# Two graph layers on eight cores: one pool of PSUM banks, grouped outer products, v's bias on VectorE, and a new order

## The edit

PSUM becomes one tensor of 8 banks, and TensorE's list names, for each step, the bank or banks that it writes; the step waits for whoever had them last. The three outer products of a graph become one step on three banks, issued one behind the other. v's bias, until now a product on TensorE with a row of shares, is added by VectorE while it copies v out of PSUM, where ScalarE copied it before. The small constants of layer 1 are prepared on GpSimd but for a first reduction. The floor of the exponent (`wlog`) is a reduction over two rows, one of which holds the constant. The query and key biases travel with the first block of x. The loads come in another order, and so do the steps of all engines (their lists are not shown, but for TensorE's beginning).

```diff
-        ("warm", 8), ("warm", 9), ("warm", 10), ("warm", 11), ("qk", 0), ("qk", 1), ("qk", 2), ("qk", 3), ("qk", 4),
-        ("qk", 5), ("v", 0), ("s", 0), ("qk", 6), ("qk", 7), ("v", 1), ("qk", 8), ("s", 1), ("qk", 9), ("qk", 10),
+        ("warm", 6, 7), ("warm", 7, 7), ("warm", 8, 7), ("warm", 9, 7), ("qk", 0, 0), ("qk", 1, 1), ("qk", 2, 2),
+        ("qk", 3, 3), ("qk", 4, 4), ("qk", 5, 5), ("qk", 6, 6), ("s", 0, 0, 1), ("s", 1, 2, 3), ("v", 0, 7),
...
-        t_bank = [psum(f"t_bank{i}", [P, 512]) for i in range(2)]
-        p_bank = [psum(f"p_bank{i}", [P, 512]) for i in range(2)]
-        scores = psum("scores", [P, 2, 512])
-        context0 = psum("context0", [P, 512])
-        context1 = psum("context1", [P, 512])
+        banks = psum("banks", [P, 8, 512])
...
+            sp.dma_start(qk_stage[:, 0], wqk[0]).then_inc(s_qk_in[0], 16)
             load_xT(0)
-            for j in range(PAIRS):
-                sp.dma_start(qk_stage[:, j], wqk[j]).then_inc(s_qk_in[j], 16)
-                if j == 0:
-                    sp.dma_start(bias_qk[:], bqk).then_inc(s_bqk, 16)
-            sp.dma_start(bias_v, bv).then_inc(s_bv, 16)
+            sp.dma_start(qk_stage[:, 1], wqk[1]).then_inc(s_qk_in[1], 16)
+            sp.dma_start(adj_in[:], adjn).then_inc(s_adj, 16)
+            sp.dma_start(qk_stage[:, 2], wqk[2]).then_inc(s_qk_in[2], 16)
+            load_xT(1)
             sp.dma_start(stage["v"], wts[0]).then_inc(s_w["v"], 16)
...
+            tenant = {}
+
+            def take(name, k, own):
+
+                for at, b in enumerate(own):
+                    if b in tenant:
+                        before, kb, place = tenant[b]
+                        if before == "wb":
+                            if not_seen(s_e, THIRDS * kb + place + 1):
+                                te.wait_ge(s_e, THIRDS * kb + place + 1)
+                        else:
+                            if not_seen(freed[before], kb + 1):
+                                te.wait_ge(freed[before], kb + 1)
...
+                    tenant[b] = (name, k, at)
+                return banks[:, own[0], :]
...
                 elif name == "v":
...
-                    te.matmul(dst[:, 0:D], row_share[:], v_rows[:], start=True, stop=False)
                     project(dst[:, 0:D], lambda a, kt: xT[:, k // GROUP % 2, a, kt, cols],
-                            lambda b, kt: w["v"][:, b, kt, :], begun=True).then_inc(pe["v"], 1)
+                            lambda b, kt: w["v"][:, b, kt, :]).then_inc(pe["v"], 1)
...
                 elif name == "wb":
...
-                    te.matmul(dst[:, 0:QUARTER * P], qwT[own, g % 2, 0, :], w_rows[own, g % 2].rearrange("p t i -> p (t i)"),
-                              start=True, stop=True).then_inc(pe["wb"], 1)
+                    if not_seen(s_rows, k + 1):
+                        te.wait_ge(s_rows, k + 1)
+                    take(name, k, own)
+                    for r in range(THIRDS):
+                        part = slice(BLOCK * r, BLOCK * r + THIRD_ROWS)
+                        last = te.matmul(banks[:, own[r], 0:QUARTER * P], qwT[part, k % 2, 0, :],
+                                         w_rows[part, k % 2].rearrange("p t i -> p (t i)"), start=True, stop=True)
+                    last.then_inc(pe["wb"], 1)
...
+                elif name == "vout":
...
+                    dve.tensor_tensor(v[:, k % V_PLACES, :], banks[:, banks_of("v", k)[0], 0:D], bias_v[:],
+                                      ALU.add).then_inc(s_v, 1)
...
                 elif name == "wlog":
...
-                    dve.tensor_scalar(wlog[:], sda[:, 0, :], -EXP_ROOM, None, ALU.max).then_inc(s_wlog, 1)
+                    dve.tensor_reduce(wlog[:], sda[:, 0:3:2, :].rearrange("p a h -> p h a"), AX_X,
+                                      ALU.max).then_inc(s_wlog, 1)
...
+                elif name == "consts":
...
+                    pool.tensor_scalar(sd_shift[:, 0, :], sd_shift[:, 0, :], -EXP_ROOM, 0.0, ALU.add,
+                                       ALU.max).then_inc(s_shift, 1)
...
+                    pool.tensor_scalar(sd_shift[:, 1, :], sd_shift[:, 0, :], -1.0, None, ALU.mult).then_inc(s_shift, 1)
...
+                    pool.tensor_scalar(prod[:, :, :, HD1], sd_shift[:], 1.0, None, ALU.mult).then_inc(s_shift, 1)
+                    pool.tensor_scalar(bias_1, bias_1, -1.0, None, ALU.add).then_inc(s_shift, 1)
```

More of the change, by code:

```diff
@@ L83 @@
+        ("sumsT", 7, 5),
     ],
     "ACT": [
[L85 to L104, removed]
@@ L105 @@
-        ("gatet", 6), ("elu", 5), ("sumsTo", 6), ("sumsTo", 7), ("elu", 6), ("out", 4), ("elu", 7), ("out", 5),
-        ("gatet", 7), ("out", 6),
+        ("whi", 0), ("whi", 1), ("xhi", 0), ("xhi", 1), ("whi", 2), ("whi", 3), ("neg", 0), ("xhi", 2), ("whi", 4),
+        ("qkout", 0), ("whi", 5), ("qkout", 1), ("xhi", 3), ("qkout", 2), ("whi", 6), ("qkout", 3), ("qkout", 4),
+        ("qkout", 5), ("qkout", 6), ("whi", 7), ("exp", 0), ("exp", 1), ("whi", 8), ("qkout", 7), ("xhi", 4),
+        ("qkout", 8), ("qkout", 9), ("pTo", 0), ("pTo", 1), ("qkout", 10), ("pTo", 2), ("qkout", 11), ("chi", 0),
@@ new lines @@
+        ("pTo", 3), ("xhi", 5), ("xhi", 6), ("chi", 1), ("exp", 2), ("whi", 9), ("exp", 3), ("qkout", 12), ("x1", 0),
+        ("qkout", 13), ("neg", 1), ("qkout", 14), ("pTo", 4), ("qkout", 15), ("x1hi", 0), ("qkout", 16), ("pTo", 5),
+        ("xhi", 7), ("pTo", 6), ("qkout", 17), ("x1", 1), ("hout", 0), ("x1hi", 1), ("hcopy", 0), ("pTo", 7),
+        ("chi", 2), ("exp", 4), ("hout", 1), ("qkout", 18), ("chi", 3), ("qkout", 19), ("pqw", 0), ("pTo", 8),
+        ("qwhi", 0), ("exp", 5), ("hcopy", 1), ("x1", 2), ("qkout", 20), ("qwTo", 0), ("pqw", 1), ("qwhi", 1),
@@ new lines @@
+        ("qkout", 21), ("qkout", 22), ("gatet", 0), ("pTo", 9), ("x1hi", 2), ("qkout", 23), ("chi", 4), ("qwTo", 1),
+        ("hout", 2), ("pTo", 10), ("hcopy", 2), ("pTo", 11), ("sumsTo", 0), ("exp", 6), ("x1", 3), ("pqw", 2),
+        ("chi", 5), ("exp", 7), ("qwhi", 2), ("elu", 0), ("x1hi", 3), ("pTo", 12), ("qwTo", 2), ("pTo", 13),
+        ("x1", 4), ("gatet", 1), ("hout", 3), ("x1hi", 4), ("chi", 6), ("hcopy", 3), ("sumsTo", 1), ("pqw", 3),
+        ("qwhi", 3), ("hout", 4), ("x1", 5), ("gatet", 2), ("elu", 1), ("pTo", 14), ("qwTo", 3), ("out", 0),
@@ new lines @@
+        ("x1hi", 5), ("hcopy", 4), ("pqw", 4), ("pTo", 15), ("sumsTo", 2), ("qwhi", 4), ("hout", 5), ("hcopy", 5),
+        ("x1", 6), ("elu", 2), ("qwTo", 4), ("x1hi", 6), ("chi", 7), ("pqw", 5), ("qwhi", 5), ("sumsTo", 3),
+        ("out", 1), ("gatet", 3), ("qwTo", 5), ("hout", 6), ("x1", 7), ("elu", 3), ("x1hi", 7), ("hcopy", 6),
+        ("out", 2), ("sumsTo", 4), ("pqw", 6), ("qwhi", 6), ("hout", 7), ("qwTo", 6), ("sumsTo", 5), ("elu", 4),
+        ("gatet", 4), ("pqw", 7), ("qwhi", 7), ("hcopy", 7), ("out", 3), ("qwTo", 7), ("elu", 5), ("gatet", 5),
@@ L107 @@
+        ("gatet", 6), ("sumsTo", 6), ("elu", 6), ("sumsTo", 7), ("gatet", 7), ("out", 4), ("elu", 7), ("out", 5),
+        ("out", 6),
     ],
     "DVE": [
-        ("xlo", 0), ("xlo", 1), ("wlo", 0), ("wlo", 1), ("wlo", 2), ("wlo", 3), ("v_rows", 0), ("wlo", 4), ("wlo", 5),
-        ("wlo", 6), ("mask", 0), ("max", 0), ("mask", 1), ("max", 1), ("rden0", 0), ("rden0", 1), ("mask", 2),
-        ("max", 2), ("mask", 3), ("wlo", 7), ("wlo", 8), ("clo", 0), ("rden0", 2), ("max", 3), ("wlo", 9), ("clo", 1),
@@ new lines @@
+        ("gate_rows", 0), ("mask", 0), ("max", 0), ("mask", 1), ("wlo", 7), ("vout", 0), ("max", 1), ("rden0", 0),
+        ("vout", 1), ("rden0", 1), ("clo", 0), ("mask", 2), ("max", 2), ("vout", 2), ("clo", 1), ("mask", 3),
+        ("rden0", 2), ("sum0", 0), ("stats0", 0), ("max", 3), ("mv0", 0), ("wabs", 0), ("wlo", 8), ("rden0", 3),
+        ("sum0", 1), ("vout", 3), ("stats0", 1), ("wlo", 9), ("mv0", 1), ("x1lo", 0), ("clo", 2), ("x1lo", 1),
+        ("mask", 4), ("mask", 5), ("max", 4), ("max", 5), ("sum0", 2), ("sd", 0), ("rden0", 4), ("vout", 4),
@@ L132 @@
     ],
     "POOL": [
-        ("heads", 0), ("xlo", 2), ("xlo", 3), ("xlo", 4), ("xlo", 5), ("norm", 0), ("x_res", 0), ("x_res", 1),
-        ("x_res", 2), ("norm", 1), ("norm", 2), ("rstd0", 0), ("norm", 3), ("x_res", 3), ("rstd0", 1), ("clip", 0),
-        ("clip", 1), ("xlo", 6), ("xlo", 7), ("prod", 0), ("norm", 4), ("prod", 1), ("rstd0", 2), ("rows", 0),
[5 rows of a table removed]
+        ("xlo", 2), ("xlo", 3), ("clip", 0), ("norm", 0), ("clip", 1), ("norm", 1), ("x_res", 0), ("xlo", 4),
+        ("xlo", 5), ("norm", 2), ("xlo", 6), ("rstd0", 0), ("norm", 3), ("consts", 0), ("rstd0", 1), ("x_res", 1),
@@ L142 @@
+        ("prod", 0), ("x_res", 2), ("xlo", 7), ("heads", 0), ("norm", 4), ("rstd0", 2), ("prod", 1), ("hb", 0),
+        ("norm", 5), ("hb", 1), ("rows", 0), ("x_res", 3), ("rows", 1), ("prod", 2), ("rstd0", 3), ("norm", 6),
[4 rows of a table added]
         ("rstd1", 5), ("rstd1", 6), ("rstd1", 7),
@@ L144, with banks_of, run @@
 }
-T_STAGES = {"sumsT", "pT", "qwT", "x1T", "wb"}
```

(135 more changed lines are left out.)

170 lines of the change are left out of this document (68 added, 102 removed), and 67 rows, old and new, of the table ORDERS.

## What the kernel has to compute

```python
x = layernorm(x + L0(x, adj)); x = layernorm(x + L1(x, adj))

def L0(x, adj):                      # 6 heads of 64
    q, k, v = heads(x @ Wq + bq), heads(x @ Wk + bk), heads(x @ Wv + bv)
    probs = softmax(q @ k.T / sqrt(64) + where(adj, 0, -9e15))
    return merge(probs @ v) @ Wf + bf

def L1(x, adj):                      # 12 heads of 32
    h = einsum('bnd,ade->bane', x, W); th = tanh(h)
    a = th @ w_src + swapaxes(th @ w_dst)
    a = softmax(where(adj, leaky_relu(a, 0.2), -999.0))
    f = elu(merge(a @ h + b))
    g = sigmoid(x @ H_w.T + H_b)
    return g * f + (1 - g) * x
```

## Where the time went without the edit

| | |
|---|---|
| time, median of 3 runs | 167.25 us (167.0 to 167.45) |
| span of the profiled execution, slowest core | 167.0 us |
| spans of the 8 cores | 162.5 to 167.0 us |
| mean granted TensorE clock of that core | 0.961 of full speed |
| busy: TensorE | 139.9 us (84%) |
| busy: VectorE | 115.2 us (69%) |
| busy: ScalarE | 99.1 us (59%) |
| busy: GpSimd | 85.3 us (51%) |
| DMA | 9.77 MB, mean 58 GB/s |

### One profiled run, no edit

The page is one execution under the profiler, slowest core; times in us unless marked ns, Lnnn a source line. Parts: engine busy times, 40 slices in busy tenths (PEclk is TensorE's granted clock), DMA queues, the critical chain, the costliest instruction groups (busy, mean ns, idle before and its releaser), DMA issues.

```text
span 167.0 us, 4126 instructions; the slowest of 8 cores (162.5 to 167.0 us)
## 1 busy us (share of the span) xinstructions
PE 139.9 (84%) x1264; PEld 122.3 (73%) x1264; DVE 115.2 (69%) x269; ACT 99.1 (59%) x292; POOL 85.3 (51%) x117
## 2 busy tenths in 40 slices
PE   5939994899999889889999998998999997797200
PEld 5939993898998678687878897797878874565100
DVE  0454214027658935987688879697798999989981
ACT  3466582489983469548556885656715864661450
POOL 5202200993304586750195388842688867275641
PEclk9999999789999999999999999999999999999855
DMA  4999998000000000000000000100010001010112
GB/s 137 222 307 292 312 324 289 28 0 4 2 0 4 0 0 2 4 0 0 4 0 2 4 2 0 47 4 0 0 53 2 2 4 47 0 53 0 47 47 94
DMA packets 4196, 9.77 MB, mean 58 GB/s; under 512 B 592, under 2 KB 2128, under 8 KB 4176
## 3 DMA queue, kind: packets, MB, share of 16 engines
q1 hardware_dynamic: 4176, 9.52, 18.4%
HBM read 7.95 MB, written 1.57 MB: 57 GB/s over the span
## 4 chain that ended last, share of the span: by engine, by line
PE 38%; DVE 22%; issue 14%; DMA 12%; POOL 5%; ACT 4%; SPq 2%; DVEq 1%; POOLq 0%; ACTq 0%
PE p_bank L481 24%; DMA xT_in<-xt 7%; DVE weights L1012 5%; DMA w_stage<-wts 5%; PE context L553 2%; DVE sum L1072 2%; PE t_bank L622 2%; POOL prod L1167 2%; DVE wlog L984 2%; PE scores L529 2%; PE t_bank L539 2%; DVE stats L1077 2%; DVE sd_shift L901 1%; PE t_bank L572 1%; PE context L639 1%
## 5 line engine op out<-in xcount | busy, mean ns | idle before, releaser
L481 PE MATMUL p_bank<-xT,w_q 128*128 128x256 f32 x108 | 16.5, 300 | 5.9 <-ACT qT L705 5.6
L481 PEld LDWEIGHTS p_bank<-xT,w_q 128*128 128x128 f32 x108 | 14.6, 200 | 6.7 <-issue 6.5
L723 ACT ACTIVATE probs<-masked,neg_max 128x128 f32<-128x128 f32 x48 | 18.5, 396 | 0.0
L1167 POOL TENSOR_TENSOR prod<-th,const 128x768 f32<-128x768 f32 x8 | 14.8, 1846 | 6.7 <-ACT th L766 6.6
L391 POOL TENSOR_TENSOR xT<-xT_in,xT 128x384 fp32r<-128x384 f32 x6 | 6.0, 1010 | 21.2 <-ACT xT L683 21.1
L1189 POOL TENSOR_TENSOR w_rows<-qwT,own_head 96x512 fp32r<-96x512 f32 x8 | 8.7, 1091 | 14.1 <-ACT qwT L827 14.1
L481 PE MATMUL p_bank<-xT,w_k 128*128 128x256 f32 x108 | 15.9, 294 | 0.0
L1153 POOL TENSOR_TENSOR probs<-probs,rden 128x768 f32<-128x768 f32 x8 | 11.7, 1468 | 8.2 <-DVE rden L944 8.2
L1012 DVE SCALAR_TENSOR_TENSOR weights<-t_bank,pqw,clip 128x128 f32<-128x128 f32 x48 | 13.3, 342 | 3.2 <-PE t_bank L622 2.9
L481 PE MATMUL p_bank<-w_h,x1T 128*128 128x384 f32 x72 | 14.6, 346 | 1.0 <-DVE x1T L871 1.0
L481 PEld LDWEIGHTS p_bank<-xT,w_k 128*128 128x128 f32 x108 | 14.4, 198 | 0.4 <-issue 0.2
(11 more groups left out here) (116 smaller groups left out, 345.9 us busy)
## 6 DMA issues: line engine op xcount, KB each, us to landing
xT_in<-xt SPq DMA_DIRECT2D x4, 384.0 KB, 10.5
x_res<-xn SPq DMA_DIRECT2D x4, 384.0 KB, 11.7
y<-x_res SPq DMA_DIRECT2D x8, 192.0 KB, 1.9
weights<-wqk SPq DMA_DIRECT2D x3, 384.0 KB, 5.8
w_stage<-wts SPq DMA_DIRECT2D x2, 576.0 KB, 9.9
weights<-wts SPq DMA_DIRECT2D x2, 576.0 KB, 8.2
const<-cst SPq DMA_DIRECT2D x1, 592.0 KB, 8.6
mix<-bv SPq DMA_DIRECT2D x1, 192.0 KB, 7.6
```

The costliest lines, as they stand in the source:

```text
L481: last = te.matmul(dst, left(a, kt), right(b, kt), start=(kt + n == 0 and not begun), stop=(kt == KT - 1 and n == 2))
L723: last = act.activation(probs0[:, k % 2, b, j * P:(j + 1) * P], masked[:, k % 2, n, :], ACT.Exp, bias=neg_max[:, k % 2, n:n + 1], accum_ou ...
L1167: pool.tensor_tensor(prod[:, :, :, 0:HD1], th[:].rearrange("p (h e) -> p h e", h=H1).unsqueeze(1).broadcast_to([P, 2, H1, HD1]), w_sd.rear ...
```

## Expected

TensorE was taken to set the pace between about 30 and 127 us, VectorE in the tail. The sum 167.25 - 3 - 4 - 2.5 - 1.5 gave 156.25, about 156.5 us, 8 in 10 between 150.5 and 163.

## Measured

New time over old: 0.957, so faster.

The kernel took 160.21 us, median of 4 runs, against 167.35 of the kernel before; the ratio is 0.957 (0.954 to 0.961). The forecast was 156.5 us with a range of 150.5 to 163.

A forecast was written before the change was run, and what follows sets the result against it.

The forecast's parts named there:

- the sum: Whole kernel: four savings of 3, 4, 2.5 and 1.5 us taken from 167.25 us, giving 156.25, about 156.5 us.
- counter-weight of up to 7 us: TensorE: denser work may be granted less clock; 0.91 from 30 to 50 us, carried to 127, would cost 7 us.
- v's bias off TensorE, counted as 3 us: TensorE: eight bias products of v, 3.3 us busy, are removed; counted as 3 us saved.
- First projections without a wait for ScalarE, counted as 4 us: Start: query and key projections need not wait for ScalarE's bank copies, 5.6 us in two pieces; loads still limit, so 4.
- Outer products, counted as 2.5 us of 3 to 6.5: TensorE: outer products issued three at a time save 3 to 6.5 us; some falls into the tail, so 2.5 counted.
- VectorE's net gain of 1.5 us: VectorE: v's bias adds 4.4 us; floor as reduction takes 4.5 off, shift's small steps go; net gain 1.5 us.

## Afterwards

### Why the prediction was right, and where its steps were wrong

The time fell from 167.35 to 160.21 us; 156.5 had been forecast, with 150.5 to 163. The direction and the range held. Run again at an undisturbed clock, the kernel took 156.88 us against 167.24, a gain of 10.4 us where the sum had 10.75. That nearness is luck: two of the sum's four terms, 7 us together, gave nothing that could be told from the noise, and some 4.8 us came from the new order, which the sum priced only at the start.

**The main cause.** The largest single part that was measured is the grouping of the outer products. The kernel before issued the 24 products of a core in 18 issues, singly and in pairs; the kernel after issues three at a time, in 8. At the median an issue held TensorE for 0.43 us, whether it carried one, two or three. With the grouping of before put back alone, the kernel took 160.76 us, 0.960 of the kernel before where the unchanged one took 0.940: some 3 us (3.2 by the ratio) of the 10.4 gained at the undisturbed clock. One product at a time cost 5.0 us. With three parts undone together (single outer products, products in v's steps, the floor with a scalar) the kernel took 164.31 us, 7.4 more; since single products undo 1.8 us too much (5.0 - 3.2), the three are worth some 5.6 us.

**The other half.** The remaining 4.8 us (10.4 - 5.6) lie in the new order with its banks, loads and constants; these were not undone one by one, and which of them gives what stays open. The traces show what kind of time it is. With the three parts undone TensorE is busy 139.7 us on the mean of the cores, 0.8 more than in the kernel before, and yet the mean span is 161.6 us against 164.0: its idle time fell from 25.1 to 21.8 us. In the unchanged kernel later it is busy 130.4 us and idle 24.3. So of the 9.4 us of work that the three parts take off TensorE, 2.5 come back as idle time. Taken as a whole, 8.6 of the 9.3 us by which the mean span fell are busy time of TensorE; that hides the waits which the new order removed. Between 40 and 71 us, for one, TensorE is busy 30.8 us on the mean of the cores, where it was busy 28.4.

**The clock took a third back.** That denser work might be granted less clock was named in the prediction as a counter-weight of up to 7 us, outside the sum, worked out from a clock of 0.91 in 30 to 50 us. That row was misread: it is the slowest core's alone. The other seven were as busy there, 20.00 of 20 us, at 1.00. The slowest core had stood idle for 3 of the 4 us from 26 to 30, and then ran 3.5 us at the lower of the clock's two levels (windows of the kernel before, busy us of TensorE in front, its clock third from the end; the slowest core, then core 3):

```profile
26.00:30.00 4.00, 1.04 (x9) 0.87 (x8) 1.64 (x3) 1.66 (x4) 1.04 (x2) 1.00 0.73 248
...
31.00:34.50 3.50, 3.50 (x19) 3.50 (x18) 0.00 (x0) 2.04 (x9) 3.50 (x3) 0.51 0.02 7
```

```profile
30.00:50.00 20.00, 20.00 (x174) 18.44 (x173) 11.41 (x18) 17.06 (x56) 9.87 (x7) 1.00 0.02 6
```

A lower clock did come, but of another kind. On the first occasion all eight cores had 0.81 to 0.84 from 22 to 36 us, and the kernel took 3.3 us more than on the second, where it had 1.00 there (0.19 of 14 us, an estimate from the granted clock, is 2.7). The stretch doesn't come with the program: neither the unchanged kernel later nor any of its eight variants had it. The Trainium skill's page "TensorE: Matmul & The Clock Gate", Part 1, describes a peak-current limiter that takes a whole die to 13/16 of the clock. The level agrees with the 0.81 of the first occasion; the same kernel with the same work had 1.00 later, so no run here shows what sets it off.

**v's bias off TensorE, counted as 3 us: mis-sized.** With a product of the same shape put back into each v step the kernel took 158.61 us, 0.938 of the kernel before, no different from the unchanged kernel's 0.940; TensorE's last transposes came 0.7 us later. The 3.3 us were busy time, eight times 414 ns; but products overlap, and the next one starts 0.18 us behind in a running stream, 1.4 us for all eight. Part of that fell into time in which TensorE otherwise stood idle.

**First projections without a wait for ScalarE, counted as 4 us: fell.** The wait was 5.6 us on the slowest core only; on the other seven it was 1.3 to 2.9. Only one of its two pieces, 2.6 us, lay at the start; in the other, 3.0 us at 26.8 to 29.7, ScalarE itself stood waiting for a load of x for 3.2 us, with the copies behind it in its list. The wait did vanish, but the start gained nothing: the first projection began at 9.3 us on the mean of the cores and not at 8.0, and its first groups ran at the lower clock level (2.26, 2.12 and 1.84 us on the slowest core, then 1.23). The last product of the first six groups starts at 17.3 us on the mean of the cores before and at 17.9 in the unchanged kernel later. With x loaded first, as before, the weights were late instead, the start came at 8.8 us on the mean and the kernel took 157.79 us, 0.936 of the kernel before.

**Outer products, counted as 2.5 us of 3 to 6.5: about right.** Some 3 us by the run with the groups of before. TensorE's own saving is ten issues of 0.43 us, 4.3; some three quarters of it reached the end.

**VectorE's net gain of 1.5 us: not measured as a whole.** The additions of v's bias are 4.3 us busy, as forecast (4.4); no run took them off VectorE again, and none put the small steps of the shift back on it. The floor fell from 757 to 159 ns each (200 forecast). But only part of that is due to its new form: with the scalar floor put back alone it took 304 ns each in the new order, and the kernel 158.14 us, 1.3 more than the unchanged one, with intervals that overlap. At the same time the low half of the factors rose from 1.4 to 5.1 us, and it takes 5.1 us with either form of the floor: that loss came with the new order and had no place in the sum.

### What to carry to other kernels

Price an instruction on TensorE by the start of the next one, not by its busy time: products that stream overlap, and small ones on different rows of the array share one issue, so grouping them paid more than removing eight full ones. Take a wait from several cores before it is counted; the slowest core's profile may show a wait that is its own. And run the unchanged kernel beside its variants: here a variant with more work had looked 1.6 us faster beside a run with a lower clock, and showed no gain beside the unchanged kernel's later run.

### What the runs showed that was not expected

TensorE's granted clock has a third reading beside its two levels: 0.81, held for some 14 us on all cores at about the same time, on one occasion and not on the other with the same kernel.

A small operation on VectorE can be held up beside GpSimd, and its form matters. In the kernel before, the floor with a scalar took more than 250 ns in 56 of 64 cases (eight graphs on eight cores), each time beside an operation of GpSimd and ending within 0.1 us of that one's end. As a reduction it took at most 181 ns in all 64, 48 of them beside GpSimd. Put back with a scalar in the new order, it was held up in 24 of 64. The low half of the factors, which takes two operands, was never held up before and in 16 of 64 after, whichever form the floor had. The timelines of VectorE and of GpSimd after, around 71 us:

```profile
70.61 2.85 DVE L840 TENSOR_TENSOR qw_parts<-pqw,qw_parts 128x24 fp32r<-128x24 f32 x1 [0.96 <-ACT qw_parts L786]
```

```profile
70.58 1.04 POOL L1164 TENSOR_TENSOR w_rows<-qwT,own_head 96x512 fp32r<-96x512 f32 x1
71.58 1.84 POOL L1122 TENSOR_TENSOR x_res<-x_res,const 128x768 f32<-128x768 f32 x1
```

An operation on 24 columns, 173 ns at the median, took 2.85 us: it ended at 73.46 us, just after GpSimd ended its second operation at 73.42. The Trainium skill's page "SBUF — State Buffer", section "SBUF: two separate sides", says that VectorE and GpSimd share one pair of ports and lock each other out for a whole instruction when VectorE reads two operands from SBUF and GpSimd reads SBUF too. This row agrees with it; no run here took GpSimd's operations away to show it.
